# Weights of the last ten pairs requested only after the same weights of the pair before have landed

## What was changed

Two waits are added in the sync engine's program. From pair 22 on it issues wkq(n) only when the second half of wkq(n-1) has landed, and wv(n) only when the second half of wv(n-1) has landed. Order, sizes and number of the loads stay, and so does the rest of the program.

```diff
 CLASS_AT = 4
+IN_STEP_FROM = 22
 SECOND_HALF = (0, 1, 1)
...
             def load_values(n):
+                if n >= IN_STEP_FROM:
+                    sp.wait_ge(v_loaded[(n - 1) % RING][1], 16 * ((n - 1) // RING + 1))
                 if n >= RING:
                     sp.wait_ge(v_done, n - RING + 1)
                 at = (n % RING * 3 + 2) * PIECE
...
                     elif n >= RING:
                         sp.wait_ge(kq_done, n - RING + 1)
+                    if n >= IN_STEP_FROM:
+                        sp.wait_ge(kq_loaded[(n - 1) % RING][1], 16 * ((n - 1) // RING + 1))
                     for i in range(2):
                         at = ((n % RING) * 3 + i) * PIECE
                         sp.dma_start(ring[:, at:at + PIECE], a["wkq"][n, i]).then_inc(kq_loaded[n % RING][i], 16)
```

## The program it belongs to

```python
q = einsum('bnf,nfd->bnd', flat, Wq) + bq          # flat: (64 images, 64 patches, 768)
k = einsum('bnf,nfd->bnd', flat, Wk) + bk
v = einsum('bnf,nfd->bnd', flat, Wv) + bv
scores = einsum('bnd,cnd->nbc', q, k) / sqrt(192)
attn = einsum('nbc,cnd->bnd', softmax(scores), v)
att = layernorm(attn) * ln_g + ln_b + flat @ p1_w + p1_b
h = ((((att @ w0 + b0) @ w1 + b1) @ w2 + b2) @ w3 + b3) @ w4 + b4
h = softmax(h + att @ p2_w + p2_b, axis=2)
h = concat([cls_tok, h], axis=1)
h = h + ssm_scan(layernorm(h))                      # 192 x 16 states, over 65 tokens
h = h + int8_layer(layernorm(h))
```

## Baseline

| | |
|---|---|
| time, median of 3 runs | 465.66 us (465.17 to 467.37) |
| span of the profiled execution, slowest core (core 7) | 462.2 us |
| spans of the 8 cores | 458.0 to 462.2 us |
| TensorE matmul busy | 391.0 us (85%) |
| TensorE weight load busy | 291.9 us (63%) |
| VectorE / ScalarE / GpSimd busy | 29% / 27% / 6% |
| moved by DMA | 138.72 MB, mean 300 GB/s |
| chain that ended last | PE 42%, DMA 42%, of that `ring<-in_wkq` 40% |

### One profiled run, no edit

The page is one execution under the profiler, slowest core; times in us unless marked ns, Lnnn a source line. Parts: engine busy times, 40 slices in busy tenths (PEclk is TensorE's granted clock), DMA queues, the critical chain, the costliest instruction groups (busy, mean ns, idle before and its releaser), DMA issues.

```text
span 462.2 us, 11303 instructions; the slowest of 8 cores (458.0 to 462.2 us)
## 1 busy us (share of the span) xinstructions
PE 391.0 (85%) x4556; PEld 291.9 (63%) x4556; DVE 135.4 (29%) x391; ACT 122.7 (27%) x445; POOL 29.0 (6%) x84
## 2 busy tenths in 40 slices
PE   0999989889976898998668889996889899979875
PEld 0999876565644566776445667764556577656674
DVE  4000110123220348520001477300014592101494
ACT  1021021116220256121002473211113732111561
POOL 0000000001000001100010020000100200100030
PEclk9999999989997999999879999999789999999858
DMA  7999999999999999999999999999999999992000
GB/s 198 346 296 359 327 341 324 346 330 344 330 334 336 336 329 341 337 334 335 331 339 337 338 324 336 338 332 335 341 328 341 344 329 337 332 330 82 1 1 9
DMA packets 23229, 138.72 MB, mean 300 GB/s; under 512 B 2805, under 2 KB 3530, under 8 KB 14602
## 3 DMA queue, kind: packets, MB, share of 16 engines
q1 hardware_dynamic: 22224, 137.09, 88.8%
q10 hardware_dynamic: 954, 0.89, 0.7%
HBM read 137.58 MB, written 0.40 MB: 299 GB/s over the span
## 4 chain that ended last, share of the span: by engine, by line
PE 42%; DMA 42%; DVE 6%; ACT 3%; issue 3%; POOL 2%; SPq 1%; ACTq 0%; POOLq 0%
DMA ring<-in_wkq 40%; PE ps_w L449 15%; PE ps_kq L449 11%; PE ps_o L449 8%; PE ps_v L449 3%; DMA ring<-in_w3t 2%; PE ps_mix L449 2%; DVE work L1112 2%; PE ps_att L449 2%; ACT d_stack L887 1%; PE ps_att L579 1%; SPq L434 1%; DVE work L1104 1%; DVE work L1122 1%; POOL d_part L1207 1%
## 5 line engine op out<-in xcount | busy, mean ns | idle before, releaser
L449 PE MATMUL ps_kq<-ring,xring 128*8 128x96 f32 (+1 forms) x2328 | 126.0, 294 | 36.4 <-DMA ring<-in_wkq 36.1
L449 PEld LDWEIGHTS ps_kq<-ring,xring 128*8 128x8 f32 (+1 forms) x2328 | 93.5, 112 | 56.2 <-issue 48.7
L449 PE MATMUL ps_v<-ring,xring 128*64 128x192 f32 x744 | 81.6, 341 | 1.1 <-DMA ring<-in_wv 1.1
L1017 DVE TENSOR_TENSOR kT_sb<-ps_att,p 96x256 f32<-96x256 f32 x32 | 13.5, 421 | 171.3 <-PE ps_att L579 171.3
L449 PEld LDWEIGHTS ps_v<-ring,xring 128*64 128x64 f32 x744 | 45.5, 137 | 22.7 <-issue 16.0
L449 PE MATMUL ps_o<-wout,work 128*128 128x192 f32 (+1 forms) x240 | 43.0, 345 | 0.9 <-DVE work L1122 0.5
L896 ACT ACTIVATE work<-ps_w,neglam 128x128 f32<-128x128 f32 (+1 forms) x120 | 32.4, 349 | 23.7 <-DVE work L1104 23.4
L449 PEld LDWEIGHTS ps_o<-wout,work 128*128 128x128 f32 (+1 forms) x240 | 33.9, 178 | 3.6 <-DVE work L1122 1.9
L1112 DVE TENSOR_TENSOR_SCAN work<-work 128x544 f32<-128x544 f32 (+5 forms) x35 | 33.4, 955 | 1.1 <-ACT work L896 1.0
L825 ACT ACTIVATE probT<-ps_att 128x16 f32<-128x16 f32 x32 | 5.9, 183 | 100.2 <-PE ps_att L449 100.1
L814 ACT ACTIVATE prob<-ps_att,smax 40x64 f32<-40x64 f32 x32 | 9.9, 309 | 80.7 <-DVE smax L1028 80.5
(11 more groups left out here) (160 smaller groups left out, 349.1 us busy)
## 6 DMA issues: line engine op xcount, KB each, us to landing
ring<-in_wkq SPq DMA_DIRECT2D x64, 1152.0 KB, 28.1
ring<-in_wv SPq DMA_DIRECT2D x63, 576.0 KB, 27.2
xring<-in_x SPq DMA_DIRECT2D x16, 768.0 KB, 28.8
ring<-in_w3t SPq DMA_DIRECT2D x3, 768.0 KB, 12.0
work<-in_w2t SPq DMA_DIRECT2D x1, 2304.0 KB, 20.3
wout<-in_w1t SPq DMA_DIRECT2D x1, 2304.0 KB, 27.2
wout<-in_wout SPq DMA_DIRECT2D x1, 2304.0 KB, 24.9
ring<-in_w SPq DMA_DIRECT2D x1, 576.0 KB, 6.4
```

Of the source, the lines that this page charges most:

```text
L449: return nc.tensor.matmul(o, l, r, start=start, stop=stop, skip_group_check=True)
L1017: v.tensor_tensor(kT_sb[:, :, :, :].rearrange("p h e c -> p (h e) c"), ps_att[0:DH, 0:256].rearrange("p (i c) -> p i c", c=NB), bk[:, n, : ...
```

## Measured

Change in run time: +1.1%.

The changed kernel takes 470.73 us (470.21 to 473.03) against 466.19 us for the kernel before. The ratio is 1.0108, with a 95% interval of 1.0075 to 1.014: slower by about 1.1%. The profiled execution has spans of 461.8 to 468.7 us on the 8 cores (before: 458.0 to 462.2).

The account below looks back on a forecast made before the run. The prediction took the loads to bound the kernel where the change acts. Levelled engines would land wkq(31)'s first half 7.1 us earlier, of which TensorE uses 3.1 us: 465.7 - 3.1 = 462.6 us, range 458.8 to 467.2.

Parts of the forecast that it names:

- the wait for wkq(31) ends last, at 414.6 us: Late key matmuls: the loads bound the kernel; TensorE's key matmuls idle 36.1 us for wkq, the last wait ending at 414.6 us.
- the tail of 47.4 us: From pair 31's keys at 414.76 us to the end at 462.2 us: claimed to have no large load in it.
- The 16 DMA engines run apart, and the gates level them: Stream's end: one engine only just done at 414.6 us, mean engine ending near 418.1; the change holds leaders at every pair.
- up to 7.1 us earlier: Landing of wkq(31)'s first half: with all engines level, near 407.5 us instead of 414.6.
- the laggard moves faster when the leaders are held: DMA stream: at share 0.33 the core moved 129 GB/s, 391 for a full share, against 310 at 0.97.
- TensorE uses 3.1 us: TensorE idles 3.3 us between 400 and 416 us, so 3.1 us of the 7.1 us was taken as gain.
- the mean engine's end: End of the stream: DMA shares summed from 412 us make 6.1 us, so the mean engine ends near 418.1 us.
- Nothing is added while 3.5 us of queued work cover the next request: Gated pairs: one wv pair, 1.18 MB or 3.5 us, stays queued while the next wkq is asked for; nothing added.
- counter-case: Gated pairs: 3.5 us queued is too little, slowest engine runs dry about 0.5 us at ten pairs; 470 us; slower 0.20.

## Review

### Why the prediction was wrong

**The main cause of the slowdown.** The new waits make requests leave when the DMA queue is nearly or fully empty; the one cause that is shown by itself is the last request. With both waits the kernel is slower by 1.08% and in a second measurement by 0.93%. A single wait put on the last load of the kernel before, wv(31) asked for only when wv(30) has landed, costs 0.60% (0.41 to 0.80) by itself. On one core of it the DMA share was 0.09 and 0.04 for four microseconds before that request, and the last load then took 3.85 us with TensorE waiting. With that wait the granted clock fell on four of the eight cores (0.50 to 0.57 in the 3 us from the landing on, at or near the lower of its two levels), and these took 1.3 to 2.4 us longer than the others from that landing to their end. The other part is the wait ahead of wkq: alone it costs 0.47% (0.24 to 0.70). What it does is to set the cores apart: the average core took 458.9 us against 459.3 before, the slowest 463.5 against 461.2, and in one execution four cores moved 326 to 330 GB/s and four 334 to 337, where all moved 335 to 337 before. With both kinds of wait left in, but each on the first half of the load, so that about 7 us of work stay queued, the loss is gone (0.9997 of the time, 0.9977 to 1.0017). Together the two kinds cost the average core 2.8 us, more than the sum of the two alone (0.4 us gained, 1.1 us lost); why is open.

**The forecast** was 462.6 us, 3.1 us less than before, in a range of 458.8 to 467.2. It came out at 470.73. (Below, the landing of a load is that of the last of the 16 DMA engines, and means are over the 8 cores.) Its points one by one, and one that it lacked:

- *What bounds the kernel there: the loads, and the wait for wkq(31) ends last, at 414.6 us.* Right for the kernel before. What it left out is how little slack the load after it has: in that trace wv(31)'s first half landed at 422.1 us and TensorE came to pair 31's values at 423.5. With 1.4 us of slack, a load that lands 5.9 us later on the mean core sets the end. In the changed kernel it landed at 428.3 us, TensorE's next matmuls began at 428.4, and the chain went through wv instead of wkq. The prediction read the chain for the one load that it named, and took the tail of 47.4 us behind it to hold no large load. It holds wv(31).
- *The 16 DMA engines run apart, and the gates level them.* The mechanism is real. From the first engine to the last took 7.8 us for the wkq loads of pairs 22 to 31 in the kernel before, and 2.6 us in the changed one.
- *Levelled, the last engine lands wkq(31) up to 7.1 us earlier, since the laggard moves faster when the leaders are held; of that TensorE uses 3.1 us.* This is the step that failed. It took the mean engine's end for what the last engine can reach, and took the speed of a laggard from the end of the stream, where most engines have nothing left to do. Levelling held the mean engine back and hardly brought the last one forward. Counted from the landing of wkq(20), ahead of all gates, the mean engine ended its part of wkq(31) after 126.0 us in the kernel before and after 130.3 and 128.9 us in two traces of the changed one; the last engine did after 130.4 us in the kernel before and after 131.5 and 130.0 us in the changed one. Up to wkq(23) the last engine did come forward, by about 2 us (34.1 and 33.6 us against 36.2), and the pairs behind lost it again. Whether TensorE could use 3.1 us was so never put to the test. Where enough stayed queued, held leaders sped the last engine up by one or two per cent: with both waits on the first half of the pair before, the pairs came 11.58 us apart instead of 11.76 us in the ungated part of the same run, and with the wv wait alone 11.62 instead of 11.75, which over nine pairs is 1.2 to 1.6 us.
- *Nothing is added while 3.5 us of queued work cover the next request.* Wrong for wkq. The prediction's own counter-case, 0.5 us lost at each of the ten pairs, named 470 us, and the time hit that number partly by luck, as half of the delay came from elsewhere. In odd pairs, where no x load lies between, the first engine's signals for wv(n-2) and for the first half of wkq(n) came 5.2 us apart in the changed kernel, where 3.5 us is the pace of a fed queue (3.5 in the kernel before, 3.6 with the wv wait alone). The last engine's came 4.05 us apart instead of 3.6. Over the nine pairs the pace went from 11.73 to 11.99 us (11.89 in a second trace), 2.4 us in all. Another 2.6 us, which the counter-case did not have, are those of the last load. With the wkq wait alone the same 5.2 and 4.05 us are there and yet the mean pace is 11.76 us; so a request that leaves late does not by itself say what the average core loses.
- *What it lacked: holding the engines might itself cost.* Not at the levelling that was tried with a long queue: with the wv wait alone, 7 us of wkq stay queued and the cores moved 333 to 339 GB/s, with the engines levelled from 7.8 to 5.0 us. With the waits on first halves the kernel took 0.9997 (0.9977 to 1.0017) of the time before, with engines levelled from 7.8 to 4.6 us.

**Where the levelling went.** With enough work queued it is worth about 1.5 us of the stream, and the late last request of the same kernel gives that back. A kernel that levels and leaves the last load free was not run, so that gain is argued from landings and not shown as a time. The loss isn't that of the first gate, though the changed kernel has a dip to 268 GB/s there (310 to 320 us on core 7): from wkq(23) on, behind it, the eight pairs up to wkq(31) took 97.4 and 96.4 us in its two traces, against 94.3 before. Twenty gated pairs cost 1.42% where ten cost 0.93 to 1.08%. But in the last ten of these twenty the pace was 11.72 us, as without gates, so what a gated pair costs isn't settled.

### What to carry to other kernels

A wait that ties a request to the landing of an earlier load needs enough bytes queued at the moment it ends. Here 3.5 us of queued work were too little and 7 us were enough. Count them for every request, and above all for the last one, for which nothing is left. A spread between DMA engines means that the last engine sets every landing, but here a gate hardly won that time back: the last engine went on at nearly the same pace, 11.58 instead of 11.76 us a pair at best. When the chain of waits names one load, look up the slack of the loads after it, too. And where the time is that of the slowest core, look at all cores: a change can leave the average core as it was and still cost time.

### What the runs showed of the hardware

The 16 DMA engines of a core drift apart under one deep queue: the spread of a wkq load grew from 5.0 us on the mean core (pairs 3 to 11) to 7.8 us (pairs 22 to 31) in the kernel before, and to 11.0 us on core 6. A gate on the landing in full brings it to 2.6 us (means of pairs 22 to 31), and it does so at once: 7.6 us for wkq(21), 4.0 for wkq(22), 1.8 for wkq(23).

Cores that are gated in this way drift apart. With the wkq wait alone the fastest and the slowest core ended 9.2 us apart (mean of nine executions), against 4.0 us in the kernel before; neighbouring cores, 0 and 1, 2 and 3 and so on, ended 5.4 us apart instead of 1.7.

TensorE's granted clock fell while it waited for the last load. With the single wait on that load it had 0.24 us of work in 2 us on core 6, and the clock went to 0.50; the matmuls that followed took 2.19 us for 12, where 12 of them take 1.20 us at a clock near 1.

A load asked for with an empty queue has a price of its own. In the changed kernel the last wv was issued at about 424.6 us on core 7, the first engine signalled its part of the first half (576 KB) at 427.8 and the last at 428.3. An estimate: at the 335 GB/s of the stream that half takes 1.8 us, which leaves about 1.4 us until the first signal, and 1.9 us until the last, for all that isn't transfer. The Trainium skill, "DMA: Bandwidth & Descriptors", section "Anatomy of one DMA", gives a fixed cost of about 2.0 us for a load of GpSimd's path. By the estimate this load of the sync engine comes near it.
